# A four-layer adjacency network on one core: counting passes, weight rounding, diagonals and coefficients are put elsewhere

## The edit

In the first choice the first eight passes keep their places behind every second product; from product 16 on there are two passes behind every three products, so that the last is behind product 50 instead of 63. The rounding of a weight product (`hi`) goes from ScalarE to GpSimd, which makes the remainder (`lo`) as before. In the middle stage VectorE takes the diagonals of the metrics straight from PSUM, the second pair of tiles first, while ScalarE copies the first pair; the copy of the second pair waits for those diagonals. GpSimd adds a group's squares at the start of the next turn instead of in the middle of the same one, once the kernels are summed. The coefficients of a group are worked out at the end of its own turn instead of at the start of the next.

```diff
@@ adjacency @@
+    passes = 1 + len(LEAPS) + BITS
+    pass_behind = {2 * k + 1 if weights is None or k < 8 else 16 + 3 * (k - 8) // 2: k for k in range(passes)}
@@ take_weights (ScalarE) @@
             if name == "ov":
                 copy(tmp[:, k % 2, :], bank[:]).then_inc(out, 1)
-                d = dst[name][0][:, c, :]
             else:
                 if w > P:
                     copy(tmp[:, k % 2, P:w], bank[:, P:w])
                 nc.scalar.activation(tmp[:, k % 2, 0:P], bank[:, 0:P], ACT.Copy, scale=0.5).then_inc(out, 1)
-                d = dst[name][0][:, TRI[c]:TRI[c] + w]
-            act.wait_ge(out, n + 1)
-            copy(d, tmp[:, k % 2, 0:w]).then_inc(w_hi, 1)
@@ halve (ScalarE) @@
-            if n % 2:
-                if n == 3:
+            if n in pass_behind:
+                if pass_behind[n] == 1:
                     act.wait_ge(cut_ready, 2)
...
-                count_above(n // 2)
+                count_above(pass_behind[n])
@@ weight_remainder (GpSimd) @@
+            pool.wait_ge(out, n + 1)
+            nc.gpsimd.tensor_copy(d[0], tmp[:, k % 2, 0:w]).then_inc(w_hi, 1)
             pool.wait_ge(w_hi, k + 1)
             nc.gpsimd.tensor_tensor(d[1], tmp[:, k % 2, 0:w], d[0].bitcast(F32), ALU.subtract).then_inc(w_lo, 1)
@@ GpSimd's program @@
             if weights is not None and n in after:
                 weight_remainder(after[n])
-            if n == 1:
+            k = pass_behind.get(n)
+            if k == 0:
                 sign_found()
-            elif n % 2 and n // 2 <= len(LEAPS):
-                leap(n // 2 - 1)
-            elif n % 2:
-                bit(n // 2 - len(LEAPS))
+            elif k is not None and k <= len(LEAPS):
+                leap(k - 1)
+            elif k is not None:
+                bit(k - len(LEAPS))
         near_kth()
@@ gnn_layer_pair, ScalarE @@
             def m_out():
                 act.wait_ge(m_made, 2 + CH * (g + 1))
                 for k in range(2):
+                    if k:
+                        act.wait_ge(mnn_ok, 8 * g + GRP)
                     copy(m[:, 2 * k:2 * k + 2, :, :].rearrange("p i k n -> p (i k n)"), mp[k][:]).then_inc(m_ok, 1)
 
             def less_diagonal():
-                for i in range(GRP):
-                    act.wait_ge(mnn_ok, 8 * g + GRP + i + 1)
+                act.wait_ge(m_ok, 2 * (g + 1))
+                for i in (2, 3, 0, 1):
+                    act.wait_ge(mnn_ok, 8 * g + (7 + i if i < 2 else GRP))
                     nc.scalar.activation(m[:, i, 1, :], m[:, i, 1, :], ACT.Identity,
                                          bias=mnn[:, i, 1:2]).then_inc(mq_ok, 1)
@@ gnn_layer_pair, GpSimd @@
-            last = ga is None and g is None
+            last, nearly = ga is None and g is None, ga is None and g is not None and gp is not None
+            delayed = (rounds[0] - 1,) if rounds and rounds[0] else ()
+            if gp is not None and not last:
+                pool.wait_ge(k_ok, GRP * (gp + 1))
+            for r in delayed:
+                add_round(r)
             root_a(0)
...
             root_a(3)
-            for r in rounds[:1]:
-                add_round(r)
+            if nearly:
+                add_round(rounds[0])
@@ gnn_layer_pair, VectorE @@
             def diagonals():
 
-                dve.wait_ge(m_ok, 2 * (g + 1))
-                for k, sign in enumerate((1.0, -1.0)):
-                    for i in range(GRP):
-                        nc.vector.tensor_tensor_reduce(out=(a_l, a_g)[k][:, i, :], in0=m[:, i, k, :], in1=s.ident[:],
-                                                       scale=sign, scalar=0.0, op0=ALU.mult, op1=ALU.add,
-                                                       accum_out=mnn[:, i, k:k + 1]).then_inc(mnn_ok, 1)
-                        if k and i == 0:
-                            dve.wait_ge(mnn_ok, 8 * g + GRP)
-                            nc.vector.tensor_scalar(q_l[:], mnn[:, :, 0], 2.0, EPS * EPS,
-                                                    ALU.mult, ALU.max).then_inc(q_ok, 1)
+                def pair(half, k):
+                    for i in (2 * half, 2 * half + 1):
+                        at = (i % 2) * 256 + k * P
+                        nc.vector.tensor_tensor_reduce(out=(a_l, a_g)[k][:, i, :], in0=mp[half][:, at:at + P],
+                                                       in1=s.ident[:], scale=(1.0, -1.0)[k], scalar=0.0, op0=ALU.mult,
+                                                       op1=ALU.add, accum_out=mnn[:, i, k:k + 1]).then_inc(mnn_ok, 1)
+
+                dve.wait_ge(m_made, 2 + CH * (g + 1))
+                pair(1, 0)
+                pair(1, 1)
+                dve.wait_ge(m_ok, 2 * g + 1)
+                pair(0, 0)
+                pair(0, 1)
+                dve.wait_ge(mnn_ok, 8 * g + 6)
+                nc.vector.tensor_scalar(q_l[:], mnn[:, :, 0], 2.0, EPS * EPS, ALU.mult, ALU.max).then_inc(q_ok, 1)
@@ coefficients, and where VectorE calls them @@
-                n = 3 * gp
-                dve.wait_ge(kl_ok, GRP * (gp + 1))
+                n = 3 * g
+                dve.wait_ge(kl_ok, GRP * (g + 1))
...
-                dve.wait_ge(kg_ok, GRP * (gp + 1))
+                dve.wait_ge(kg_ok, GRP * (g + 1))
...
-                    if i == 0:
-                        coefficients()
...
-            if C:
-                coefficients()
             if A:
                 xw_lo_(1)
...
             if B:
                 kernel_g()
+                coefficients()
```

## The computation

```python
def _ada_gcn(xn, weight, bias):             # layers 0 and 2; 512 nodes, weight = adj
    x_norm = xn / max(norm(xn), 1e-12)
    mean_sim = einsum('nbl,mbl->nm', x_norm, x_norm) / B
    A = top k + 1 of each row of mean_sim without itself, k = 153
    An = dinv[:, None] * A * dinv[None, :]  # dinv = rsqrt(A.sum(axis=0))
    xw = einsum('nbl,lo->nbo', xn, weight)
    return einsum('sd,sbl->dbl', An, xw) + bias

def _L1_gnn_ref(h, causal_mask, W_lang, W_grav, W_V, W_O, ...):
    z_l, z_g, v = h @ W_lang.T, h @ W_grav.T, h @ W_V.T
    A_l = relu(cosine(z_l, z_l)) * not_eye
    A_g = exp(-d2(z_g, z_g) / (2 * sigma * sigma)) * not_eye
    K = w_l * row_stochastic(A_l * causal_mask) + (1 - w_l) * row_stochastic(A_g * causal_mask)
    return (K @ v) @ W_O.T                  # causal_mask = adj

x = layernorm(x + layer0(x)); x = layernorm(x + layer1(x))
x = layernorm(x + layer2(x)); x = layernorm(x + support_product(x))   # support = kernel = adj
```

## The kernel as it stood

| | before |
|---|---|
| median of 3 runs | 1536.53 us (1536.26 to 1537.41) |
| the profiled execution | 1532.57 us, span 1530.8 us |
| busy PE / PEld | 1431.6 (94%) / 1201.5 (78%) us |
| busy DVE / ACT / POOL | 1162.9 (76%) / 844.9 (55%) / 595.2 (39%) us |
| mean granted clock of TensorE | 0.972 of full |

### Profiler output for the unedited kernel

The page is one execution under the profiler, slowest core; times in us unless marked ns, Lnnn a source line. Parts: engine busy times, 40 slices in busy tenths (PEclk is TensorE's granted clock), DMA queues, the critical chain, the costliest instruction groups (busy, mean ns, idle before and its releaser), DMA issues. The chain is left out here.

```text
span 1530.8 us, 26694 instructions
## 1 busy us (share of the span) xinstructions
PE 1431.6 (94%) x7544; PEld 1201.5 (78%) x7544; DVE 1162.9 (76%) x2945; ACT 844.9 (55%) x1565; POOL 595.2 (39%) x922
## 2 busy tenths in 40 slices
PE   6998996899999999999999999998998987999996
PEld 6887885688888888778888888877887876777774
DVE  5996993566676766776677767766886996999997
ACT  6754873345444454455454554446453873777775
POOL 5960332112221132223312332124160334999996
PEclk9999997899999999999999999999999996999998
DMA  9802953212211223122321223126330771444442
GB/s 359 291 13 104 395 217 110 76 36 76 82 50 46 103 75 110 62 82 75 110 96 59 99 75 110 49 97 230 129 110 28 214 233 28 145 144 144 144 143 104
DMA packets 88028, 185.63 MB, mean 121 GB/s; under 512 B 9888, under 2 KB 10016, under 8 KB 86432
## 3 DMA queue, kind: packets, MB, share of 16 engines
q1 hardware_dynamic: 87968, 184.92, 34.9%
HBM read 134.55 MB, written 50.33 MB: 121 GB/s over the span
## 5 line engine op out<-in xcount | busy, mean ns | idle before, releaser
L952 POOL TENSOR_TENSOR rs_a<-ve_a,neghalf 128x1 f32<-128x1 f32 x64 | 40.1, 627 | 409.1 <-DVE nm_a L946 409.1
L1245 PE MATMUL bank<-wov,ht_hi 128*128 128x512 f32 x512 | 161.9, 397 | 0.0
L236 PE MATMUL bank<-xn_lo,xn_hi 128*128 128x512 f32 (+1 forms) x640 | 154.4, 373 | 7.6 <-DVE v_lo L1642 4.0
L1642 DVE TENSOR_TENSOR y_lo<-bank,y_hi 128x512 fp32r<-128x512 f32 x128 | 84.1, 687 | 86.9 <-ACT y_hi L1389 86.7
L214 ACT ACTIVATE xn_hi<-xn 128x512 fp32r<-128x512 f32 x128 | 80.7, 631 | 97.3 <-DVE xn L207 74.2
L1452 ACT ACTIVATE xo<-xo,nb_b,rs_b 128x512 f32<-128x512 f32 x64 | 52.1, 815 | 132.9 <-POOL nb_b L954 132.9
L1389 ACT ACTIVATE y_hi<-bank 128x512 fp32r<-128x512 f32 x128 | 70.4, 584 | 99.1 <-PE bank L1218 94.7
L219 DVE TENSOR_TENSOR xn_lo<-xn,xn_hi 128x512 fp32r<-128x512 f32 x128 | 115.7, 904 | 9.4 <-ACT xn_hi L214 9.2
L227 PEld LDWEIGHTS bank<-xn_hi 128*128 128x128 f32 x512 | 96.6, 193 | 19.5 <-ACT xn_hi L214 1.7
L1218 PE MATMUL bank<-ht_hi,u_lang 128*128 128x512 f32 x320 | 109.6, 391 | 0.8 <-issue 0.7
L2004 PE MATMUL bank<-an_hi,xw_hi 128*128 128x512 f32 x256 | 105.8, 413 | 4.1 <-ACT an_hi L768 2.9
(11 more groups left out here) (262 smaller groups left out, 4109.9 us busy)
## 6 DMA issues: line engine op xcount, KB each, us to landing
xw_dram<-stage SPq DMA_DIRECT2D x64, 256.0 KB, 5.2
stage<-xw_dram SPq DMA_DIRECT2D x64, 256.0 KB, 2.7
stage<-in_x SPq DMA_DIRECT2D x64, 256.0 KB, 2.8
between<-xo SPq DMA_DIRECT2D x64, 256.0 KB, 2.1
xres<-between SPq DMA_DIRECT2D x32, 512.0 KB, 6.7
x_at<-between SPq DMA_DIRECT2D x64, 256.0 KB, 2.9
xin<-between SPq DMA_DIRECT2D x64, 256.0 KB, 2.7
out<-xo SPq DMA_DIRECT2D x64, 256.0 KB, 2.0
```

What stands on the lines that cost most here:

```text
L236: mm = self.nc.tensor.matmul(out, h[:, c * P:(c + 1) * P], l[:, a:b], start=(i == 0 and c != 1), stop=False, skip_group_check=True)
L952: nc.gpsimd.tensor_tensor(root, var_eps, neghalf, ALU.pow).then_inc(root_ok, 1)
L1245: mm = nc.tensor.matmul(yp[i % 2][:], ht[a][:, c, i, :], wov[b][:, c, :], start=(c == 0 and n == 0), stop=(c == CH - 1 and n == 2))
L1642: nc.vector.tensor_tensor(lo, full, hi.bitcast(F32), ALU.subtract).then_inc(done, 1)
```

## Timing with the edit

Faster: a run takes 1.3% less time than it did.

The changed kernel took 1516.92 us (median of 4 runs, 1513.52 to 1520.09) beside 1536.63 us before: a ratio of 0.9871, 95% interval 0.9849 to 0.9893, some 20 us less where 9 were forecast. The two profiled executions differ by 15.2 us (spans 1530.8 and 1515.6 us). Single executions of the kernel before lay between 1529.4 and 1537.4 us over both sets of runs, so the place of the gain is read from the traces and its size from the ratios.

The account below looks back on a forecast made before the run. The prediction took TensorE to set the path in both changed places, nearly saturated in the middle stage. First choice 1, coefficients 7, diagonals 1 and additions 0 summed to 9 us: 1536.5 to 1527.5 us, range 1516 to 1537.

Parts of the forecast that it names:

- the moved additions: Middle stage: GpSimd's additions of squares, moved to the next turn, lie on an idle engine; forecast at 0 us.
- the diagonals from PSUM: Middle stage: they end VectorE's wait for the copies, but the second copy then waits for VectorE; forecast at 1 us.
- VectorE's 19.7 us wait for the copies: Middle stage: VectorE's wait for ScalarE's copies, which diagonals read from PSUM were to end.
- TensorE's 10.4 us of waiting for the remainders: Middle stage: wait for remainders of the turned tiles, read as in 8 turns; 1 us of it was to go.
- The coefficients: Middle stage: worked out at a turn's end, they free ScalarE's scaling earlier; about half of 15.4 us, 7 us.
- The first choice: Opening stage: limits about 2 us sooner, less 1 us for products that come late; 1 us net.
- The two prices inside: First choice: GpSimd's rounding priced at most like the subtraction, 1.27 us; 1 us taken back for late products.
- the forecast's way to the other side: Denser counting costs 6 us in the first choice, later remainders eat the middle stage's gain: about 1541 us; chance of slower 0.08.

## Review

### Why the prediction was wrong

The direction was right and the time lay just inside the range (0.9 us above its lower end), but 9 us were forecast and about 20 measured by the medians, 15.2 by the two profiled executions.

**The main cause.** Most of the gain lies in the turns of the middle stage, and about 10 of the 17.6 us that 14 of them gave are the end of a collision that the forecast had not seen. In ten of the turns GpSimd's additions of squares ran at the same time as VectorE's diagonals, and a diagonal, which reads both its inputs from SBUF, was held up when it began inside an addition, until that addition had ended: mostly 0.86 and 1.36 us instead of 0.28 us, in one or two of eight. That delay went on through ScalarE and the remainders of the turned tiles to TensorE, which sets the turn (with the additions alone moved ScalarE's wait for the diagonals fell from 22.1 to 9.0 us). The change takes it out twice over. With the additions alone moved to the next turn the kernel took 1522.14 us beside 1532.25 us (ratio 0.9920), with the diagonals alone read from PSUM 1522.98 us (0.9923), and with the additions put back into the changed kernel 1516.03 us, as fast as the changed kernel (1516.92 us). Either is enough, worth 9 to 10 us in the turns, and the second adds nothing that shows.

**The step that failed.** The forecast set the moved additions at 0 us, since they lie on an engine with idle time, and the diagonals from PSUM at 1 us; each alone was worth 9 to 10 us. It priced the diagonals by VectorE's 19.7 us wait for the copies in front of them. That wait was worth nothing: with the additions alone moved it stayed (12.3 us in ten turns) and the gain came all the same, and with the diagonals alone moved it went, the turns without additions stayed at 48.28 us, and VectorE waited 20 us more in front of its remainders. What counted was that the same instruction took 0.28 us at the least and 1.36 us at the most. The forecast also read TensorE's 10.4 us of waiting for the remainders as spread over 8 turns: 3.6 us of it lies ahead of the turns and stayed, and 0.8 to 1.0 us stood in each of seven turns, all of them turns with two long diagonals.

**The coefficients** were forecast at 7 us, half of the 15.4 us for which TensorE's weight loads waited for the sum of the kernels, because the last two remainders on VectorE come later. With the coefficients alone moved the 14 turns took 6.8 us less by the trace (0.5 us each), and the whole kernel 3.8 us less by the medians (ratio 0.9970, 0.9953 to 0.9987). The cause was right, but that half was the right price was in part luck: the matmuls themselves, where the weight loads show 15.4 us, had stood only 0.54 us a turn (9.1 us in the whole trace), and all of that went. In the turns the later remainders cost TensorE nothing that shows; at the end of the pipeline its wait for the last of them grew from 4.0 to 5.4 us, in each of the three traces with the coefficients moved and in no other.

**The first choice** was forecast at 1 us net, by the argument that the counting ends 13 products sooner but that GpSimd's program holds the limits back behind the last weight remainder. The pair of traces agrees: VectorE still waits 20.43 us instead of 21.16, the limits come 0.45 us sooner, and the first of the turns measured starts at 323.78 us in both. The two prices inside were off in opposite ways: the rounding on GpSimd took 0.61 us, not up to 1.27, and the weight product came 2.0 us later, counted from the stage's first product, not 1 us. No run had the new first choice alone, and by the other traces its gain may be anything from 0 to 2.7 us; that the denser counting would cost 6 us, the forecast's way to the other side, none of them shows.

**The sum.** By the traces the turns gave 17.6 us: 6.8 for the coefficients and 10.2 for the collision make 17.0. 2.4 us were lost behind the turns, and the spans differ by 15.2 us. Two things stand behind the turns in all three traces with the coefficients moved and in none of the others: the wait of 5.4 instead of 4.0 us just named, and a fall of the granted clock from 1.00 to 0.50 (from the 2.4 to the 1.2 GHz level) just after TensorE had stood 1.15 to 1.19 us; in the others it stood 0.71 us there and kept 1.00. In the changed kernel the lower level lasted from about 1005 to 1011 us, while products of 128x512 started 0.43 us apart instead of 0.23. By an estimate from the granted clock of each 2 us of the trace there, that is 3.4 us of work at full clock, and half as much in the other two; smaller waits that are gone there balance part of it. What made the clock fall was not isolated, nor why the ratio of the runs gives 16 to 23 us where the two traces differ by 15.2. In the turns TensorE is now busy for 674.79 of 675 us as the profile counts it, with 6.1 us of waiting left in its weight loads.

The Trainium skill has a rule that bears on the step that failed: "SBUF — State Buffer", section "Who interferes with whom", says that a VectorE instruction with two SBUF inputs contends with a GpSimd instruction that reads SBUF. The section "Summary: rules for kernel authors" of the same page of the Trainium skill adds that the second one to issue is fully blocked until the first finishes. The trace agrees on the blocking (the diagonals that began inside an addition took 0.86 and 1.36 us and ended 0.15 us behind it), on the order (the diagonal that began 0.06 us before an addition took 0.28 us) and, with the diagonals read from PSUM, on its absence (0.28 to 0.29 us beside an addition of 1.29 us).

### What to carry to other kernels

Compare the shortest and the longest duration of one instruction form before pricing a wait in front of it: here 0.28 against 1.36 us pointed at 10 of the 17.6 us, and the 19.7 us of waiting beside it were worth nothing. Work on an idle engine isn't free if it runs beside an instruction on the critical path that it can hold up, here GpSimd's additions beside a VectorE instruction with both inputs in SBUF; moving the work to another place or letting the instruction read one input from PSUM gave the same 9 to 10 us. And when a long wait is to fall because its producer ends sooner, follow the producer's program in order: VectorE's wait of 21 us for the limits stayed at 20 because one late weight product stood in front of the last step.

### What the runs showed of the hardware

That a VectorE reduction of 128x128 with both inputs in SBUF can take 1.36 us beside GpSimd's additions, and 0.29 us with one input in PSUM, was not expected by the forecast. The hold goes by which of the two began first: of three diagonals in a row the one begun inside the third addition took 0.86 us, the next, begun in the gap of 0.14 us before the fourth, 0.28 us, and the third, begun inside the fourth, 1.36 us; the fourth addition, begun 0.06 us behind a diagonal, took 1.36 us where the others took 1.29 or 1.30. GpSimd's rounding of a 128x512 tile took 0.61 us, half of its subtraction of the same size (1.26 us).
